# Splitting six PSUM banks four and two, instead of three and three, between row maxima and exponents of an attention kernel

### Which function is being tuned?

```python
x = L0_attn_x                       # (16, 512, 128) f32
xn = _layernorm(x, axis=-1)
qkv = (xn @ Wqkv + bqkv).reshape(B, L, 3, H, Hd)      # H = 16, Hd = 8
q, k, v = ...                       # (B, H, L, Hd)
q, k = apply_rope(q, k)
scores = jnp.einsum('bhqd,bhkd->bhqk', q, k) / math.sqrt(Hd)
probs = jax.nn.softmax(scores, axis=-1)
out = jnp.einsum('bhqk,bhkd->bhqd', probs, v)
out = out.transpose(0, 2, 1, 3).reshape(B, L, D)
attn = out @ Wout + bout
x = x + attn + ffn(xn, ...)         # router, top 32 of each expert, gated products, scatter-add
```

### What was edited?

The exponents keep two PSUM banks, and the bank that they give up goes to the maxima. As the exponents start 12 steps after the maxima, in the bank that has to serve for turning rows before that, the ring of the maxima has three banks for its first 48 matrices and four from then on. The waits follow: a maximum product waits for the maximum four before it, an exponent product for the exponent two before it.

```diff
-        SM, ST, PV, MISC = (0, 1, 2), (3, 4, 5), 6, 7
+        SM, ST, PV, MISC = (0, 1, 2, 3), (4, 5), 6, 7
...
+        def sm_bank(n):
+
+            return SM[n % 3] if n < 4 * LEAD else SM[n % 4]
...
-                after(pe, max_done, n - 2)
+                if n == 4 * LEAD + 3:
+                    pe.wait_ge(xT_made, B - 1)
+                after(pe, max_done, n - 2 if n < 4 * LEAD + 4 else n - 3)
                 rows = slice(HALF * r, HALF * r + SCORE_ROWS)
-                nc.tensor.matmul(psum[:, SM[n % 3], :], q_stack[rows, b % SLOTS, a, m * P:(m + 1) * P],
+                nc.tensor.matmul(psum[:, sm_bank(n), :], q_stack[rows, b % SLOTS, a, m * P:(m + 1) * P],
                                  k_stack[rows, b % SLOTS, a, :], start=True, stop=True).then_inc(sm_done, 1)
...
                 m = 64 * b + 4 * s + j
-                if m < 3:
-                    pe.wait_ge((xT_made, xT_made, rh_made)[m], B - 1 + m % 2)
+                if m < 2:
+                    pe.wait_ge((xT_made, rh_made)[m], B - m)
...
-                after(pe, exp_done, m - 2)
+                after(pe, exp_done, m - 1)
...
-                nc.tensor.matmul(psum[:, ST[m % 3], :], k_stack[rows, b % SLOTS, a, i * P:(i + 1) * P],
+                nc.tensor.matmul(psum[:, ST[m % 2], :], k_stack[rows, b % SLOTS, a, i * P:(i + 1) * P],
                                  q_stack[rows, b % SLOTS, a, :], start=True, stop=True).then_inc(st_done, 1)
...
-                        nc.scalar.activation(probsT[:, 4 * (step % 3) + j, :], psum[:, ST[m % 3], :], ACT.Exp,
+                        nc.scalar.activation(probsT[:, 4 * (step % 3) + j, :], psum[:, ST[m % 2], :], ACT.Exp,
                                              scale=SCALE).then_inc(exp_done, 1)
...
-                nc.vector.tensor_reduce(mx[:, chunk % 2, at:at + 1], psum[:, SM[n % 3], :], AX_X, ALU.max
+                nc.vector.tensor_reduce(mx[:, chunk % 2, at:at + 1], psum[:, sm_bank(n), :], AX_X, ALU.max
                                         ).then_inc(max_done, 1)
```

### What did one profiled run look like?

One profiled execution on the slowest core, in us unless ns is written; L12 is line 12 of the kernel. 1 busy time (PEld: TensorE's weight loads), 2 busy tenths in 40 slices (PEclk: granted clock), 3 DMA queues, 4 the chain that ended last, 5 costly groups with the idle time before them and its releaser, 6 DMA issues.

```text
span 884.1 us, 15028 instructions
## 1 busy us (share of the span) xinstructions
PE 788.1 (89%) x5126; PEld 253.2 (29%) x5126; DVE 742.5 (84%) x1300; ACT 689.8 (78%) x1366; POOL 491.8 (56%) x490
## 2 busy tenths in 40 slices
PE   3797779799999999999999999999999999999972
PEld 1332112223332323323233332323232233323320
DVE  6797999698989898999998989899899898998601
ACT  2884667588888888888888888888888888888880
POOL 7832003646686747566667675748675756444250
PEclk9897989899999999999999999999999999999996
DMA  9981722632837374645537282817364543831231
GB/s 246 263 199 40 191 94 89 169 47 64 173 62 175 60 170 69 160 68 141 95 111 125 61 171 35 203 31 184 67 158 68 148 86 65 168 73 22 35 44 53
DMA packets 94414, 99.08 MB, mean 112 GB/s; under 512 B 16437, under 2 KB 82998, under 8 KB 91190
## 3 DMA queue, kind: packets, MB, share of 16 engines
q1 hardware_dynamic: 75154, 85.80, 39.1%
q0 software_dynamic: 19184, 12.33, 11.3%
HBM read 54.05 MB, written 47.19 MB: 114 GB/s over the span
## 4 chain that ended last, share of the span: by engine, by line
PE 67%; DVE 20%; ACT 8%; issue 3%; DMA 2%; SPq 0%; ACTq 0%; DVEq 0%
PE psum L578 22%; PE psum L549 17%; DVE mx L880 13%; PE psum L512 7%; PE psum L566 7%; ACT probsT L796 4%; PE psum L650 4%; DVE xT L946 2%; PE psum L586 2%; PE psum L530 2%; PE psum L491 2%; ACT xT L779 2%; ACT oT L749 1%; PE psum L480 1%; DVE xt L950 1%
## 5 line engine op out<-in xcount | busy, mean ns | idle before, releaser
L880 DVE TENSOR_REDUCE mx<-psum 128x1 f32<-128x512 f32 x1024 | 646.1, 682 | 70.7 <-PE psum L549 63.0
L796 ACT ACTIVATE probsT<-psum 128x512 f32<-128x512 f32 x1024 | 569.8, 601 | 145.7 <-PE psum L566 141.1
L549 PE MATMUL psum<-k_stack,q_stack 48*128 48x512 bf16 x1024 | 329.2, 389 | 29.3 <-DVE mx L880 22.1
L566 PE MATMUL psum<-q_stack,k_stack 50*128 50x512 bf16 x1024 | 324.1, 388 | 9.5 <-DVE late L828 3.7
L578 PE MATMUL psum<-probsT,v_ones 128*32 128x512 f32 x2048 | 276.3, 611 | 10.5 <-ACT oT L749 6.6
L549 PEld LDWEIGHTS psum<-k_stack,q_stack 48*128 48x128 bf16 x1024 | 69.9, 94 | 353.2 <-DVE mx L880 322.8
L1093 POOL DMA_INDIRECT lg<-xn_rows,idx_all x64 | 63.4, 990 | 89.8 <-DVE w_all L931 72.8
L1110 POOL DMA_INDIRECT out_dram<-xt,idx_all x64 | 101.1, 1579 | 19.5 <-issue 14.3
L566 PEld LDWEIGHTS psum<-q_stack,k_stack 50*128 50x128 bf16 x1024 | 66.7, 94 | 25.5 <-ACT probsT L796 17.1
L578 PEld LDWEIGHTS psum<-probsT,v_ones 128*32 128x32 f32 x2048 | 41.8, 108 | 97.6 <-issue 53.9
L512 PE MATMUL psum<-e_split,w_split 128*128 128x512 f32 x192 | 62.7, 435 | 7.7 <-issue 5.7
(11 more groups left out here) (113 smaller groups left out, 613.0 us busy)
## 6 DMA issues: line engine op xcount, KB each, us to landing
stack_dram<-split SPq DMA_DIRECT2D x32, 384.0 KB
q_stack<-stack_dram SPq DMA_DIRECT2D x30, 384.0 KB, 6.6
k_stack<-stack_dram SPq DMA_DIRECT2D x30, 384.0 KB, 8.4
stack_dram<-split SPq DMA_DIRECT2D x32, 256.0 KB
o_dram<-oT SPq DMA_DIRECT2D x256, 18.0 KB
stack_dram<-split SPq DMA_DIRECT2D x32, 128.0 KB
out_dram<-in_L_attn_x_dram SPq DMA_DIRECT2D x16, 256.0 KB, 3.5
w<-in_L_ffn_w_dram SPq DMA_DIRECT2D x32, 128.0 KB
```

Of the source, the lines that this page charges most:

```text
L549: nc.tensor.matmul(psum[:, SM[n % 3], :], q_stack[rows, b % SLOTS, a, m * P:(m + 1) * P], k_stack[rows, b % SLOTS, a, :], start=True, stop ...
L566: nc.tensor.matmul(psum[:, ST[m % 3], :], k_stack[rows, b % SLOTS, a, i * P:(i + 1) * P], q_stack[rows, b % SLOTS, a, :], start=True, stop ...
L796: nc.scalar.activation(probsT[:, 4 * (step % 3) + j, :], psum[:, ST[m % 3], :], ACT.Exp, scale=SCALE).then_inc(exp_done, 1)
L880: nc.vector.tensor_reduce(mx[:, chunk % 2, at:at + 1], psum[:, SM[n % 3], :], AX_X, ALU.max).then_inc(max_done, 1)
```

### What were the times without the change?

| | before |
|---|---|
| device time, median of 3 runs | 887.7 us (886.34 to 891.39) |
| profiled execution | 885.73 us, span 884.1 us |
| TensorE matmul busy | 788.1 us (89%) |
| VectorE busy | 742.5 us (84%) |
| ScalarE busy | 689.8 us (78%) |
| GpSimd busy | 491.8 us (56%) |
| from 300 to 400 us: TensorE, VectorE, ScalarE busy | 95.68, 90.48, 83.85 us |
| from 830 to 860 us: TensorE, VectorE, ScalarE busy | 25.52, 3.19, 25.51 us |

### Did it help?

Slower: a run takes 4.3% more time than it did.

| | before | after |
|---|---|---|
| device time, median of 4 runs | 887.02 us (883.77 to 891.39) | 924.09 us (922.54 to 929.75) |
| ratio | | 1.0426, 95% interval 1.039 to 1.0462 |
| profiled execution | 885.73 us, span 884.1 us | 923.88 us, span 922.3 us |
| maxima done from 200 to 800 us | 800 | 767 |

The account below looks back on a forecast made before the run. VectorE's maxima were taken as the tightest stream, idle 44.9 us from 200 to 800 us. Losses of 24, 13 and 3 us less 10 us made 30 us more, about 917 us; predicted 915 us, 893 to 945.

Parts of the forecast that it names:

- The shorter ring limits both streams: TensorE's in-order issue, a maximum and an exponent product by turns: the exponents' two banks hold back maxima too; no separate size.
- Light steps lose 0.3 us: About 80 steps with no or a short task: values' products start 0.3 us later, 24 us in all.
- About 90 steps with a ScalarE copy or tanh: Product four waits for exponent two by up to 0.45 us; 0.15 us a step, 13 us in all.
- The fourth bank gives back 10 us: Maxima's extra bank: 10 us of VectorE's idle time given back, set against the losses.
- The last 12 steps lose 3 us: End of the kernel, where only exponents are left: some 3 us lost.
- The other side, 866 us: ScalarE's idle time absorbs the waits, half of VectorE's 45 us comes back: about 866 us; chance of faster 0.12.

### Why was the prediction right, and where its terms were off?

The prediction was 915 us, 893 to 945, slower with a chance of 0.80; measured were 924.09 us against 887.02 us, ratio 1.0426 (1.039 to 1.0462). Direction, main mechanism and range held, and the sum was 7 us short of the measured rise. It came as near as that partly by luck, since several of its terms were off in opposite directions.

For what follows: the kernel runs in 256 steps. In each, TensorE makes four pairs of products, one for a row maximum (VectorE reads it) and one for an exponent (ScalarE reads it). Between pairs two and three stand the products of probabilities and values of an earlier step, and behind pair four one task, a piece of other work, or none. A step without a long task is called light. Where sums over steps are given, they cover 212 steps of the middle.

The main cause: with two banks for the exponents, TensorE, which issues in order, has to wait at an exponent product until ScalarE has finished the exponent two before it. This wait, put alone into the kernel before with all banks left as they were, took 924.0 us. With three banks for the maxima and two for the exponents the kernel took 925.21 us. If the four banks for the maxima had cost the time, the second would have stayed at 887 us, and if the new places of the matrices had, the first. And when only half of the columns of each exponent were computed (384 ns in place of 600), four and two banks took 860.89 us against 871.47 us for three and three: the loss goes when ScalarE gives its banks back sooner.

Point by point:

- *The shorter ring limits both streams.* Held. VectorE got a bank and idled more, 66.3 us against 44.9 between 200 and 800 us, since the maximum product stands in line behind an exponent product that waits. Issuing each maximum product one place earlier, ahead of it, did not help: it put 0.22 us more ahead of an exponent product, steps of 2.94 us became 3.12, and the kernel took 962.79 us. The Trainium skill (Perfetto Trace Analysis, Optimization Strategy) says that the same gap repeating on the engine that should be saturated can mean too few buffers in SBUF or PSUM. The trace agrees only in part: VectorE's gaps were there, but the fourth buffer on its own side gave 2.5 us in 212 steps, as the ring that was short was ScalarE's.
- *Light steps lose 0.3 us, some 80 of them, 24 us.* Two errors that partly cancel. A step that took 2.49 us takes 2.93, so the loss is 0.44 us. The prediction divided the 2.78 us of a row of five exponents evenly and let exponents three and four, for which the next step's products have to wait, end at 505.68 and 506.24. In the trace of the kernel before, taken one by one, they are

```profile
505.29 0.60 ACT L796 ACTIVATE probsT<-psum 128x512 f32<-128x512 f32 x1
...
505.78 0.59 ACT L796 ACTIVATE probsT<-psum 128x512 f32<-128x512 f32 x1
```

  and end at about 505.88 and 506.37, as an exponent lasts 0.60 us though the next starts 0.49 us behind the start of the one before. With the 0.06 us from such an end to the product that waits for it, and 0.31 from there to the values' products (both measured in the kernel after), these start at about 506.74 in place of 506.32, 0.42 us later by this estimate. But only 37 of 212 steps were that short before. The others without a long task took 2.7 to 3.3 us already: those without any task took 2.49 us behind an expert's output or transposes, and 2.99 to 3.30 behind its gate, its value or the maxima's transpose, which have a part for VectorE in the step after them. The term came to 16.4 us.
- *About 90 steps with a ScalarE copy or tanh between exponents one and two lose 0.15 us each, 13 us.* The sum was near, its spread wrong. The k and v projections (25 steps) lost 8.9 us, all others of this kind about 4 us. A v step of the kernel after, in the timeline:

```profile
559.37 1.06 PE L584 MATMUL psum<-probsT,v_ones 128*32 128x512 f32 x8
559.78 0.68 ACT L685 ACTIVATE raw<-psum,bqk 128x512 f32<-128x512 f32 x1
560.35 1.68 ACT L802 ACTIVATE probsT<-psum 128x512 f32<-128x512 f32 x3
...
561.01 0.39 PE L572 MATMUL psum<-q_stack,k_stack 50*128 50x512 bf16 x1
...
561.32 1.16 PE L534 MATMUL psum<-wqkv,xT 128*128 128x128 f32 x8
...
562.95 1.06 PE L584 MATMUL psum<-probsT,v_ones 128*32 128x512 f32 x8
```

  ScalarE's copy for the k projection stands between exponents one and two, exponent two ends about 560.95, and the fourth exponent product waits for it until 561.01; only then comes the task. The step takes 3.58 us, against 3.16 for its counterpart before. In the step after an expert's gate the same wait costs nothing. Before, then after:

```profile
531.09 0.59 ACT L779 ACTIVATE xT<-psum 128x512 f32<-128x512 f32 x1
...
532.46 0.96 PE L512 MATMUL psum<-e_split,w_split 128*128 128x512 f32 x3 [0.17 <-DVE xT L946]
```

```profile
550.10 0.59 ACT L785 ACTIVATE xT<-psum 128x512 f32<-128x512 f32 x1
...
551.23 0.39 PE L572 MATMUL psum<-q_stack,k_stack 50*128 50x512 bf16 x1
...
551.55 0.96 PE L516 MATMUL psum<-e_split,w_split 128*128 128x512 f32 x3
```

  The fourth exponent product waits until 551.23 after the change, but the task behind it had to wait for VectorE's part of the gate anyway: it starts 1.37 us after the tanh before, and 1.45 us after it now. Both steps take 3.30 us from one values' group to the next. A new wait costs only what it exceeds the old one by.
- *The fourth bank gives back 10 us.* Mis-sized: with the longer wait for ScalarE in both, four banks for the maxima in place of three gave 2.5 us in the middle steps. Most of it came in seven steps without a task behind an expert's gate, which took 3.14 to 3.30 us before and with the wait alone, and 2.91 to 2.94 us with the fourth bank. Some 10 us came back only in a kernel with half exponents, where four and two banks were 10.6 us ahead of three and three.
- *The last 12 steps lose 3 us.* They and what follows lost 7.0 us (from 836.68 to 884.1 us before, from 867.91 to 922.3 us after). A group of four steps at full clock lost 1.2 us; what was missed is the clock, which fell to 0.50 for about ten microseconds, so that a group of four steps took 15.38 us. The same four took 11.85 us at full clock in the kernel with the wait alone, so the drop cost about 3.5 us, and without it the term would have been 3.5 us, near the 3.
- *The other side, 866 us, by ScalarE absorbing the wait with its idle time.* It fell. ScalarE's idle time did not shrink but grew, from 95.1 to 110.4 us: it is time in which ScalarE has read all that TensorE could write ahead, as behind the values' products, and a shorter ring makes more of it.

### What carries over to other kernels?

Before a PSUM bank is moved from one reader to another, close the cycle of the ring that gives it up: the longest burst of other work between two of its products, plus the time from product to reader, plus as many reads as the ring has banks, plus the way back to the burst. If that is more than the step (here 2.91 against 2.49 us), the ring sets the pace, however idle its reader looks. Take the ends of the reads one by one: a mean over a row of overlapping instructions puts them too early. On an engine that issues in order, two rings that take turns are held back together by the shorter one; a bank is worth its gain only on the side whose wait ends last, and here that changed sides when the exponent went from 600 to 384 ns.

### What did the runs show of the hardware?

- Two products of TensorE in opposite halves of its rows start together (both at 600.01 us in the kernel before), and the next one in the same half starts 0.22 to 0.23 us later. The Trainium skill (TensorEngine Tiling (Array Packing), Key Properties) says that different tiles of the array can execute in parallel; the trace agrees, with four products in 0.53 us.
- TensorE issues in order, but a product can start ahead of one that stands before it. In the kernel with the maxima one place earlier the order is maximum, exponent, maximum, exponent, and the rows show both maxima at 649.54 us and the first exponent product at 649.76. So four products took 0.54 us in that order too, where nothing had to be waited for, and that kernel's 962.79 us came, in its light steps, from the exponent products' later start.
- ScalarE's exponents of 128x512 last 0.60 us each but start 0.49 us apart when their products are ready (505.29 and 505.78 us in the kernel before).
- The granted clock fell late in the kernel after. From 867.91 to 879.74 us TensorE was busy 9.72 of 11.83 us, and then the clock was 0.50 from 879.74 to 889.70 us; the kernel before had 9.05 of 10.64 us busy and kept 1.00. The four steps concerned took 15.38 us, also in the profiles of two banks and three and of the maxima moved ahead. In the run with the wait alone TensorE was just as busy ahead of them (9.73 of 11.83 us), the clock stayed up, and they took 11.85 us. So the drop cost 3.5 us, and why one execution has it and another not stays open.
- Which matrix lies in which PSUM bank made no difference that could be measured: the wait alone with the old banks and the two-and-three split of the banks give 924.0 and 925.21 us and the same 212 steps to 0.01 us (666.04 and 666.03).
